# Turning a sub-block's probabilities behind the expert tiles, and loading the next stage's keys and queries during the solve

### Which function is being tuned?

```python
logits = jnp.einsum('bhqd,bhkd->bhqk', q, k) * scale
probs = jax.nn.softmax(logits + causal_mask, axis=-1)          # 16 heads of 8 channels
L = jnp.eye(s) - jnp.tril(probs, -1)
rhs = jnp.diagonal(probs, axis1=-2, axis2=-1)[..., None] * v
A = jax.scipy.linalg.solve_triangular(L, rhs, lower=True)
...
x = x + s * silu(expert_output)                                # s: A projected back; top 2 of 8 experts
```

### Which lines change?

Three edits in `attend` and `solve_block`.

- PE: `turn_next(c + 1)` moves from in front of the sub-block's tiles to behind them, ahead of `turn_rows(c)`.
- DVE: `turn_before(c + 1)` moves from behind the row loop of c to the end of `add_before(c)`, ahead of that loop; the products into `Pn` (now `scale_probs`) move ahead of `keep_rows(c - 1)`.
- SP: in solving stretches 0 to 2, behind `load_rows` of the third sub-block's first tile, SP waits for the end of the row loop of sub-block 1 and then issues the next stage's keys of b = 0 and queries of b = 0 and 1. The attention stages 1 to 3 leave these loads out and wait on new semaphores (`pre_keys`, `pre_queries`) that are kept over the barriers.

```diff
+                def next_loads(sp):
+                    for half in range(2):
+                        load_keys(sp, I + 1, 0, half, Kst[0], k_stack, pre_keys[half])
+                    for b in range(2):
+                        load_queries(sp, I + 1, b, Qmax[b], Qexp[b], q_stack, max_dram, pre_queries[b])
...
             for b in range(B):
                 free(b - 2, NSLOT // 2)
-                load_keys(b, 0)
+                if b or not fetched:
+                    load_keys(sp, I, b, 0, Kst[b % 2], k_stack, keys_in[b % 2][0])
                 free(b - 2, NSLOT)
-                load_queries(b)
-                load_keys(b, 1)
+                if b >= 2 or not fetched:
+                    load_queries(sp, I, b, Qmax[b % 2], Qexp[b % 2], q_stack, max_dram, queries_in[b % 2])
+                if b or not fetched:
+                    load_keys(sp, I, b, 1, Kst[b % 2], k_stack, keys_in[b % 2][1])
...
                 steps.load_rows(sp, k)
+                if next_loads and k == tiles[2].start:
+                    sp.wait_ge(row_done, 2 * ops)
+                    next_loads(sp)
...
             for c in range(NSUB):
-                if c + 1 < NSUB:
-                    turn_next(c + 1)
                 for k in tiles[c]:
...
                     steps.down(pe, k)
+                if c + 1 < NSUB:
+                    turn_next(c + 1)
                 turn_rows(c)
...
-            def add_before(c):
+            def scale_probs(c):
...
+
+            def add_before(c):
                 add_term(c, before[:, :, 0:HD].rearrange("p q d -> p d q"))
+                if c + 1 < NSUB:
+                    turn_before(c + 1)
...
+            turn_before(0)
             for c in range(NSUB):
-                turn_before(c)
+                scale_probs(c)
                 if c:
                     keep_rows(c - 1)
                 add_before(c)
```

More of the change, by code:

```diff
@@ L973, in _, with query_loads, load_keys, load_queries @@
                 nc.gpsimd.memset(Qmax[0][:, :, :], 0.0)
+        pre_keys = [sem(f"pre_keys{half}") for half in range(2)]
+        pre_queries = [sem(f"pre_queries{b}") for b in range(2)]
         for I in range(-1, LT):
-            attend(nc, I, A, vT_dram, ident, Kst, Qmax, Qexp, k_stack, q_stack, max_dram, mx, mxp, mxT,
+            attend(nc, I, pre_keys, pre_queries, A, vT_dram, ident, Kst, Qmax, Qexp, k_stack, q_stack, max_dram, mx, mxp, mxT,
                    masks, identb, Ed, Eoff, Apos, one, RT, bank, big, send_rest)
             if I >= 0:
-                solve_block(nc, I, Ed, RT, before, rZ, Pn, prod, later, term, A, Apos, ident, bank, big[3], steps)
-def attend(nc, I, A, vT_dram, ident, Kst, Qmax, Qexp, k_stack, q_stack, max_dram, mx, mxp, mxT, masks,
+                def next_loads(sp):
[3 more added lines that the diff above has]
+                        load_queries(sp, I + 1, b, Qmax[b], Qexp[b], q_stack, max_dram, pre_queries[b])
+                solve_block(nc, I, next_loads if I + 1 < LT else None, Ed, RT, before, rZ, Pn, prod, later, term, A, Apos, ident, bank, big[3], steps)
+def query_loads(I):
+    return 2 * (2 * (I >= 0) + (I + 1 < LT))
+def load_keys(sp, I, b, half, Kst, k_stack, done):
+    slots = slice(half * NSLOT // 2, (half + 1) * NSLOT // 2)
+    keys = min(I + 2, LT) * P
+    sp.dma_start(Kst[:, slots, 0:keys], k_stack[b, :, :, slots, 0:keys].rearrange("h r s t -> (h r) s t")).then_inc(done, 16)
+def load_queries(sp, I, b, Qmax, Qexp, q_stack, max_dram, done):
+    for hh in range(2):
+        r = slice(64 * hh, 64 * hh + ROWS)
+        if I >= 0:
+            sp.dma_start(Qexp[r, hh::2, :], q_stack[b, hh, :, :, I * P:(I + 1) * P]).then_inc(done, 16)
+            sp.dma_start(Qexp[64 * hh + ROWS:64 * hh + ROWS + 3, hh::2, :],
+                         max_dram[b, hh].rearrange("s p q -> p s q")).then_inc(done, 16)
+        if I + 1 < LT:
+            sp.dma_start(Qmax[r, hh::2, :], q_stack[b, hh, :, :, (I + 1) * P:(I + 2) * P]).then_inc(done, 16)
+def attend(nc, I, pre_keys, pre_queries, A, vT_dram, ident, Kst, Qmax, Qexp, k_stack, q_stack, max_dram, mx, mxp, mxT, masks,
            identb, Ed, Eoff, Apos, one, RT, bank, big, send_rest):
@@ L991, in attend @@
     scale = float(HD) ** -0.5
-    n_loads = 2 * (2 * now + ahead)
+    n_loads, fetched = query_loads(I), I >= 1
     keys_now, keys_ahead = (I + 1) * P, (I + 2) * P
@@ L1109, in _ @@
                 for s in range(NSLOT):
+                    half = 2 * s // NSLOT
                     if s == 0:
-                        pe.wait_ge(queries_in[b % 2], 16 * n_loads * (b // 2 + 1))
+                        if fetched and b < 2:
+                            pe.wait_ge(pre_queries[b], 16 * sum(query_loads(i) for i in range(1, I + 1)))
+                        else:
+                            pe.wait_ge(queries_in[b % 2], 16 * n_loads * (b // 2 + 1 - fetched))
                     if s % (NSLOT // 2) == 0:
-                        pe.wait_ge(keys_in[b % 2][2 * s // NSLOT], 16 * (b // 2 + 1))
+                        if fetched and b == 0:
+                            pe.wait_ge(pre_keys[half], 16 * I)
+                        else:
+                            pe.wait_ge(keys_in[b % 2][half], 16 * (b // 2 + 1 - (fetched and b % 2 == 0)))
                     if now:
@@ L1180, in turn_probs, with solve_block @@
     return last
-def solve_block(nc, I, Ed, RT, before, rZ, Pn, prod, later, term, A, Apos, ident, bank, wide, steps):
+def solve_block(nc, I, next_loads, Ed, RT, before, rZ, Pn, prod, later, term, A, Apos, ident, bank, wide, steps):
     k0 = I * steps.N // LT
```

14 lines of the change are left out of this document (removed).

### What did one profiled run look like?

One profiled execution on the slowest core, in us unless ns is written; L12 is line 12 of the kernel. 1 busy time (PEld: TensorE's weight loads), 2 busy tenths in 40 slices (PEclk: granted clock), 3 DMA queues, 4 the chain that ended last, 5 costly groups with the idle time before them and its releaser, 6 DMA issues. The chain is left out here.

```text
span 1377.1 us, 29569 instructions
## 1 busy us (share of the span) xinstructions
PE 969.1 (70%) x10741; PEld 766.2 (56%) x10762; DVE 900.3 (65%) x3559; ACT 464.2 (34%) x1066; POOL 343.4 (25%) x390
## 2 busy tenths in 40 slices
PE   5377499990647044976769986869987777987754
PEld 5165399980512023665646565746656665776643
DVE  5656272224779244988768888868878981048967
ACT  2233244434224101421125521135531126941215
POOL 1277155550027262012210012210002130002231
PEclk9997699995569577976779977779986698987777
DMA  9398598846116874510025411033421005421108
GB/s 219 47 204 225 135 253 228 234 133 164 33 34 197 267 179 107 150 42 21 25 70 128 106 44 40 26 96 111 120 67 43 17 29 149 142 57 34 31 30 235
DMA packets 241824, 153.95 MB, mean 112 GB/s; under 512 B 80432, under 2 KB 226096, under 8 KB 241424
## 3 DMA queue, kind: packets, MB, share of 16 engines
q1 hardware_dynamic: 232528, 133.04, 37.6%
q0 software_dynamic: 9152, 19.02, 4.2%
HBM read 96.76 MB, written 55.24 MB: 110 GB/s over the span
## 5 line engine op out<-in xcount | busy, mean ns | idle before, releaser
L1157 DVE TENSOR_REDUCE mx<-banks 128x1 f32<-128x384 f32 (+3 forms) x352 | 203.0, 635 | 67.3 <-PE banks L1088 54.6
L1329 DVE TENSOR_TENSOR prod<-A,Kst_Pn 128x8 f32<-128x8 f32 (+30 forms) x992 | 180.9, 224 | 0.6
L1335 DVE TENSOR_REDUCE A<-prod 128x4 f32<-128x8 f32 (+30 forms) x992 | 175.9, 219 | 0.0
L1137 ACT ACTIVATE Eoff<-banks 128x256 f32<-128x256 f32 (+2 forms) x192 | 114.9, 598 | 101.2 <-PE banks L1073 92.1
L800 POOL DMA_INDIRECT o_dram<-step_o,step_to x80 | 82.5, 1032 | 261.5 <-ACT step_o L789 249.3
L1071 PE MATMUL banks<-Qexp,Kst_Pn 128*128 128x256 bf16 x640 | 115.1, 282 | 36.4 <-DMA Qmax<-q_stack 29.5
L1139 ACT ACTIVATE Ed<-banks 128x256 f32<-128x256 f32 x256 | 98.0, 383 | 110.9 <-PE banks L1073 110.9
L1084 PE MATMUL banks<-masks,identb 128*128 128x128 bf16 (+2 forms) x352 | 89.1, 253 | 61.1 <-DMA Qmax<-q_stack 51.0
L1269 POOL TENSOR_TENSOR A<-A,Kst_Pn 128x256 f32<-128x256 f32 x16 | 19.3, 1205 | 428.1 <-DVE Kst_Pn L1299 428.1
L1088 PE MATMUL banks<-Kst_Pn,Qmax 128*128 128x128 bf16 (+3 forms) x491 | 115.2, 305 | 0.0
L782 ACT ACTIVATE step_h<-banks 128x512 f32<-128x512 f32 x80 | 47.4, 597 | 178.6 <-PE banks L756 178.5
(11 more groups left out here) (197 smaller groups left out, 1808.9 us busy)
## 6 DMA issues: line engine op xcount, KB each, us to landing
Kst_Pn<-k_stack SPq DMA_DIRECT2D x32, 512.0 KB, 4.1
rows_dram<-blank SPq DMA_DIRECT2D x12, 858.0 KB, 12.0
e_w<-in_L_w1T_dram SPq DMA_DIRECT2D x39, 256.0 KB, 2.8
e_w<-in_L_w2T_dram SPq DMA_DIRECT2D x39, 256.0 KB, 3.4
Qmax<-q_stack SPq DMA_DIRECT2D x64, 96.0 KB
Qexp<-q_stack SPq DMA_DIRECT2D x64, 96.0 KB
Kst_Pn<-k_stack SPq DMA_DIRECT2D x16, 384.0 KB, 4.4
step_xt<-rows_dram SPq DMA_DIRECT2D x40, 132.0 KB, 2.2
```

The costliest lines, as they stand in the source:

```text
L1137: nc.scalar.activation(Eoff[:, n % 4, 0:I, :, :].rearrange("p j h q -> p (j h q)"), big[n % n_big][:, 0:I * 2 * P], ACT.Exp, scale=scale)
L1157: nc.vector.tensor_reduce(out, logits, AX_X, ALU.max, negate=True).then_inc(max_done, 1)
L1329: nc.vector.tensor_tensor(prod[:, ds, 0:r + 1], A[:, ds, k0:k0 + r + 1], Pn[:, c * SUB + r:c * SUB + r + 1, 0:r + 1].broadcast_to([P, HD / ...
L1335: nc.vector.tensor_reduce(A[:, ds, k0 + r], prod[:, ds, 0:r + 1], AX_X, ALU.add).then_inc(row_done, 1)
```

### How long did it take before?

| what | us |
|---|---|
| median of 3 executions | 1378.62 (1378.52 to 1380.69) |
| the profiled execution | 1379.12 |
| its span, first to last instruction | 1377.1 |
| solving stretches 0 to 3 (from, to) | 598 to 712, 805 to 916, 1029 to 1143, 1224 to 1338 |
| attention stages 1 to 3 | 712 to 805, 916 to 1029, 1143 to 1224 |
| PE, DVE busy in the span | 969.1, 900.3 |

### What was expected?

Solving stretches were taken as a chain of row loops and seams, attention stages as starting late on loads. Terms -17.0 + 0.3 + 9.4 - 0.8 + 2.0 + 0.8 + 1.5 + 0.3 = -3.5 us gave 1375.1, range 1368.0 to 1381.0.

### Faster or slower?

Faster: a run takes 0.7% less time than it did.

The changed kernel takes 1369.5 us, median of 5 executions (1368.32 to 1371.37), against 1379.5 for the kernel before, median of 5 (1378.52 to 1383.35): 0.993 of its time, 95% interval 0.9912 to 0.9949. It is faster by 0.7%; 0.25% was forecast. The profiled execution after took 1371.37 us, the longest of its five, with a span of 1369.4; the earlier trace rows come from one of 1379.12 with a span of 1377.1. So of the 10 us between the medians 7.7 can be found by laying the two traces side by side, and about 2 are the spread of the executions.

A forecast was written before the change was run, and what follows sets the result against it.

The forecast's parts named there:

- Start of the stages: Attention stages 1 to 3: PE starts at the barrier's release, 17.0 us gained, less 0.3 for ACT's table load.
- The transpose ahead of the first loop: Head of each solving stretch: transpose and reciprocal delay the first row loop by 2.34 us, 9.4 lost over four.
- The seams behind sub-blocks 0 and 1: Eight seams after row loops 0 and 1: `keep_rows` starts earlier, limited by `turn_rows` at low clock; 0.8 us gained.
- The seam behind sub-block 2: Four seams after row loop 2: `turn_rows` at half clock, 1.89 us, PE's lag staying 0.98; 2.0 us lost in all.
- The late row load in stretch 1: Sub-block 2's second tile: its row load, queued behind the new loads, costs 0.3 us (0 to 2).
- a wait of PE for `step_xt`: Sign of being wrong: PE was forecast not to wait for the row loads of sub-block 2.
- Later sums: PE's sums after `turn_rows`: 0.8 us lost to the low clock, 1.5 to instruction fetches beside the new loads.
- my rival with costs at their bounds: New transposes at 2.95 us and fetches at 1.12: +0.8, 1379.4 us, no change; chance 0.12.
- The 0.8 for the clock: Later sums behind sub-block 2's `turn_rows` start at the low clock: 0.2 us lost each, 0.8 in all (0 to 2).
- the clock did not hold: Rival: `turn_rows` runs at clock 1.00 at all seams, 1363.9 us, or at sub-block 2 alone, 1371.1; chance 0.14.
- the early start was not lost: Rival: stages start early but wait for something else, half of the 17.0 us goes, 1383.6 us; chance 0.04.
- the row loads were late: Rival: sub-block 2's row loads come late behind 14 transfers on SP's queue, 11.6 us lost, 1386.7 us; chance 0.10.

The follow-up runs named there:

- the kernel with the row loads first: Changed kernel with the next stage's loads issued behind the row loads of all three tiles of sub-block 2 instead of the first: 1370.42 us, 0.9916.

### Why was the prediction right, and which term was mis-sized?

**Start of the stages: right.** -16.4 measured, -16.7 forecast, and the loads alone gave it as well. PE starts 0.94 us behind the last `keep_rows`, with no wait for a load.

**The transpose ahead of the first loop: right in kind, 1.9 too dear.** 2.37 us each, where 2.34 had been read from the earlier trace rows. What I missed is that the same edit takes PE's narrow transposes away from the head, so that POOL's product and DVE's beside it shrink by 0.5 and 0.4 us. The earlier trace rows showed them long, and I used that very row as the price of POOL and DVE standing side by side.

**The seams behind sub-blocks 0 and 1: right in kind, 1.3 too small.** `turn_rows` ends last, at the low clock, as forecast: 0.27 us (0.26 behind sub-block 1) each. My allowance of 0.2 for POOL was not needed: its product ends 0.12 to 0.15 us behind the start of `keep_rows` in all eight seams, and `keep_rows` takes 1.05 us. Here the Trainium skill (SBUF — State Buffer, the section on its two physically separate sides) had the better number: by its rule an operation that reads PSUM alone does not wait for POOL, which gave 2.4; 2.1 was measured. The trace agrees, but an overlap of 0.15 us tests the rule little.

**The seam behind sub-block 2: right in kind, 1.3 too small.** `turn_rows` went from 1.04 to 1.94, 1.94, 1.49 and 1.92 us. PE's lag, which I kept constant, grew in two stretches to 1.51 and 2.76. The late row load in stretch 1 was forecast at 0.3, bounds 0 to 2: against the kernel with the row loads first it cost about 1.9 in its place, nearly the upper bound, of which up to 1.1 can be the difference that the lag shows by itself. The pause is 0.69 of it; the next `down` took 3.38 us, where it took 2.05 with the row loads first and 2.76 with no early loads. I had named a wait of PE for `step_xt` as a sign that I am wrong, and in this stretch it came.

**Later sums: this is the mis-sized term.** +2.3 forecast (0.8 for the clock, 1.5 for fetches), -3.0 measured. The fetches beside the loads were dearer than forecast (+3.1, near the 3.4 of my rival with costs at their bounds; I had named "grow by over 1 us" as what would make me wrong, and in stretch 2 they grew by 1.6). But the sums of sub-blocks 1 and 3 lost 6.1, for which the prediction had nothing. I had priced a fetch by the one wait of 1.12 us in the earlier trace rows, and never listed all twelve sums: three of them were 7.3 to 7.9 us long, with two waits each, and two of these three depend on where the narrow transposes stand. For these waits the Trainium skill (Runtime: NRT & Kernel Launch, Instruction fetch mechanics) says that crossing a block is mostly hidden; here each of the twelve sums waits 1.06 us or more for it.

The 0.8 for the clock is hidden in these waits. In the sums of sub-block 3 in stretches 1 to 3 the granted clock went from 1.00 to 0.50, and the products up to the wait from 2.15, 1.54 and 1.51 us to 3.37, 2.42 and 2.33. But the waits went from 2.01, 2.35 and 2.29 us to 1.06, 1.07 and 1.13, as the packets came 2.5 to 2.8 us behind the start of the sums before and 2.1 to 3.0 now. The three together went from 15.27 to 14.80 us: the products lost far more than my 0.2 each, and the wait that followed took it up.

Why a fetch starts earlier when narrow transposes stand behind the tiles is not settled. The traces show that it does (during the transposes, 678 to 680, against 682 to 684), not what sets it off.

The rivals: the clock did not hold, the early start was not lost, and the row loads were late in one stretch of three, by less than a microsecond. The likeliest case was the right one, and 1369.5 lies in the range of 1368.0 to 1381.0. 5.3 us of the error are the later sums, 3.2 the head and the seams behind sub-blocks 0 and 1, all three too pessimistic; the seam behind sub-block 2 and the small changes of stages and loops took 4.1 back. That the whole is 0.7% and not near the forecast 0.25% is luck as far as the prediction goes: without the 6.1 us of the sums of sub-blocks 1 and 3, which nothing in it foresaw, the two traces would differ by 1.5 us.

### What carries over to other kernels?

A wait that a trace calls "issue" is worth a list of its own: take all instances of the same code, and compare their lengths, before pricing one from a single row; moving cheap instructions can double or remove such waits without changing any dependency. Transfers that are issued early should not run beside a stretch in which an engine crosses many instructions quickly: 8.4 us later they were as early for the next stage, and the sums showed no cost. A wait for something that comes at its own time hides what becomes slower ahead of it: here the low clock cost the products 0.8 to 1.2 us and the sums nothing. And an edit that bundles moves is better priced one by one: here the loads alone carried all of the gain, and the transpose ahead of the first loop cost most of a further 0.8%.

### What had not been expected of the hardware

- DVE's 128x1024 transpose took 1.90 us alone, 2.17 and 2.53 beside PE's narrow transposes, and 3.99 us at the end of stage 3 beside 32 of them. The granted clock was 0.50 beside the 2.17 and the 2.53, and 1.00 in the first 2 us of the 3.99; what makes the difference is not settled. POOL's product took 1.07 to 1.09 us without them and 1.53 to 1.57 with them in three orders of the code, but 1.15 to 1.16 with them in a fourth.
- PE's wait for "issue" in the sums of sub-block 2 went from 1.39 to 2.10 us in stretch 0, where 1.4 MB, nearly all keys and queries, were moved from 648 to 660, and from 1.28 to 2.87 in stretch 2; there it was back at 1.25 when the loads started behind the sums.
